# Attention on one core: ScalarE's copy of the output block behind the two high parts, in each second unit

## The chip, the cores and the metric

The kernel runs on one core of a Trainium2 chip. The metric is the device time of one execution in microseconds (us); lower is better. The engines are called by the profile's names: PE (TensorE's matmuls) and PEld (its weight loads), DVE (VectorE), ACT (ScalarE), POOL (GpSimd), SP (the queue that issues DMAs).

## The reference

Eight images of 512 channels and 1024 positions go through one layer: attention with eight heads over the normalised image, and then a mixture of 16 experts in which each expert picks its 128 best tokens of each image. Cut to what matters here:

```python
q, k, v = _proj(x, Wq, bq), _proj(x, Wk, bk), _proj(x, Wv, bv)
scores = jnp.einsum('bhnd,bhmd->bhnm', q, k) * scale
attn = jax.nn.softmax(scores, axis=-1)
out = jnp.einsum('bhnm,bhmd->bhnd', attn, v)
x = x + _proj(out, Wo, bo)
...
gating, index = jax.lax.top_k(affinity, k)
h = jax.nn.gelu(jnp.einsum('bekd,edh->bekh', x_in, w1) + b1)
x_e = jnp.einsum('bekh,ehd->bekd', h, w2) + b2
```

The change touches the attention alone.

## The kernel before, in words

All matmuls run in a 32-bit format whose operands are split in two: a **high part** (a copy that rounds) and a **low part** (the value less its high part), so a product is two or three matmuls.

In the attention the work of one image is cut into 64 **units** u: one head and 128 query rows each; two units make a **block** m of 256 rows (32 blocks an image, 4 a head). For a unit, PE makes the scores S (`scores`, line 1017), DVE takes their row maxima (`maximum`, line 826), ACT takes exponentials into `prob` (`exponentials`, line 585; a short second instruction of the same line reads the row sums, and it is this one that raises `exp_done`), PE turns the probabilities in two halves c = 0 and 1 into the two banks of `ring` (`turn_probs`, line 50), ACT copies each half to SBUF as the high part (`high_of_probs`, line 594), DVE makes the low part (line 901). When both units of a block are turned and split, PE multiplies the block with v in four parts of four matmuls (`product_with_v`, line 1070) into bank m % 2 of `O`, and raises `pv_done` at the end of the fourth. ACT copies that bank to `oHL` (`copy_output`, line 651) and raises `o_copied`; POOL adds the two halves up (lines 506 and 508) and, at the end of a head, multiplies by the inverse row sums (line 518).

Nothing is scheduled by a tool: each engine has its own instruction stream, in the order in which the Python loops emit it, and semaphores between them. The loops of all engines run over a step s from 3 to 63. In step s:

- PE: scores of unit s, then two parts of a block's product with a turned half between and after them. In an odd step s = 2m + 5 these are parts 0 and 1 of block m, in the even step after it parts 2 and 3. The turned halves are those of unit s - 2. At s = 15, 31 and 47 PE leaves the product out, and makes it in the step behind, where the next pair of heads is also projected (line 970).
- ACT: the exponentials of unit s - 1, and the two high parts of unit s - 2. In each even step from 8 on it also copies block (s - 8) / 2, whose product PE ended two steps earlier. In the steps 50, 52, 54, 55, 57 and 59 it makes a piece of the high part of the output as well (`high_of_output`, line 642).
- DVE: the maximum of unit s, and the low parts of unit s - 2.

Three waits tie ACT and PE around the change. The first part of block m overwrites the bank that block m - 2 left, so it waits for that block's copy; scores of unit s overwrite the S of unit s - 2, so they wait for its exponentials; and the first high part of an even unit overwrites the PT of the block two before, so it waits for that block's product:

```python
if m >= 2:                                     # product_with_v, part 0 (line 1066)
    pe.wait_ge(o_copied, b * BLOCKS + m - 1)
...
if s >= 2:                                     # scores (line 1014)
    pe.wait_ge(exp_done, j * UNITS + s - 1)
...
if u // 2 >= 2 and u % 2 == 0 and c == 0:      # high_of_probs (line 593)
    act.wait_ge(pv_done, j * BLOCKS + u // 2 - 1)
```

A turned half also waits for the low part that was made from its bank of `ring` one unit earlier.

Of the kernel before, what the change touches and what calls it, by code (L numbers as in the profile page):

```python
# [37 lines left out]
def ring_proj(p, r):  # L38

    return NT + 4 * p + (2 * (UP * p - 2) if p else 0) + r  # L40


def ring_probs(u, c):

    return NT + 4 * min(PAIRS, (u + 2) // UP + 1) + 2 * u + c
# [71 lines left out]
def attention(nc, x, wT, b_row, b_col, gate, out, n2_dram, aff_dram, ident, halves, best_a, pos_a,  # L117
# [9 lines left out]
    with ExitStack() as ctx:  # L127
# [164 lines left out]
        def piece(j):  # L292

            if j < EARLY:
                return j // 2, slice(j % 2 * 512, j % 2 * 512 + 512)
            return PAIRS - 1, slice((j - EARLY) * QC, (j - EARLY) * QC + QC)

        def norms_of_piece(j):

            return 2 * (j // 2) + 2 if j < EARLY else H - 1 + (j - EARLY) + 1  # L300
# [253 lines left out]
        def _(act):  # L554
            def root(n, count, tiles):

                act.wait_ge(ve_done[n], count + 1)
                nc.scalar.activation(std[:, n, tiles], ve[:, n, tiles], ACT.Sqrt).then_inc(std_done[n], 1)

            def high_of_norm(j, i):  # L560
                k = ring_norm(i)
                act.wait_ge(ring_filled, j * RING + k + 1)
                nc.scalar.activation(nT[:, 0, :, i * P:(i + 1) * P],
                                     ring[:, k % 2, :].rearrange("p (k t) -> p k t", k=KC),
                                     ACT.Copy).then_inc(ring_hi, 1)

            def high_of_v(j, i):
                act.wait_ge(v_sum, j * NT + i + 1)
                src = tok[:, i % 4, :].rearrange("p (a h d) -> p a h d", a=PAIRS, h=2)
                nc.scalar.activation(V[:, i, :, 0:4:3, :], src, ACT.Copy).then_inc(v_hi, 1)  # L570

            def high_of_proj(j, p, r0=0, r1=4):
                for r in range(r0, r1):
                    k = ring_proj(p, r)
                    act.wait_ge(ring_filled, j * RING + k + 1)
                    cols = slice((r % 2) * 512, (r % 2) * 512 + 512)
                    for odd in range(2):
                        rows = slice(D * odd, D * odd + D)
                        dst = kd[rows, odd, 0, cols] if r < 2 else qs[rows, odd, cols]
                        nc.scalar.activation(dst, ring[rows, k % 2, :], ACT.Identity,  # L580
                                             bias=bqk[rows, 1 - r // 2, p:p + 1]).then_inc(ring_hi if odd else even_hi, 1)

            def exponentials(j, s):
                act.wait_ge(max_done, j * UNITS + s + 1)
                nc.scalar.activation(prob[:, s % 2, :], S[:, s % 2, :], ACT.Exp, bias=nmax[:, s:s + 1],  # L585
                                     accum_out=rsum[:, s:s + 1]).then_inc(exp_done, 1)

            def high_of_probs(j, u):
                for c in range(2):
                    k = ring_probs(u, c)  # L590
                    act.wait_ge(ring_filled, j * RING + k + 1)
                    if u // 2 >= 2 and u % 2 == 0 and c == 0:
                        act.wait_ge(pv_done, j * BLOCKS + u // 2 - 1)
                    nc.scalar.activation(PT[:, 0, u // 2 % 2, 4 * c:4 * c + 4, u % 2 * P:u % 2 * P + P],  # L594
                                         ring[:, k % 2, :].rearrange("p (m q) -> p m q", m=4),
                                         ACT.Copy).then_inc(ring_hi, 1)
# [6 lines left out]
            def copy_affinities(j):  # L603
                for i in range(2):
                    act.wait_ge(affT_filled, j * 2 + i + 1)
                    nc.scalar.activation(affT[:, 512 * i:512 * i + 512], O[0:E, 1 - i, :], ACT.Copy
                                         ).then_inc(affT_copied, 1)
# [30 lines left out]
            def image(b, last):  # L638
                def high_of_output(j):
                    chunk, cols = piece(j)  # L640
                    act.wait_ge(o_norm, b * NORMS + norms_of_piece(j))
                    nc.scalar.activation(oS[:, 0, chunk, cols], oT[:, chunk, cols], ACT.Copy).then_inc(os_hi, 1)

                def copy_output(m):
                    act.wait_ge(pv_done, b * BLOCKS + m + 1)
                    if m >= BLOCKS - HEAD_BLOCKS:
                        cols = slice(m % HEAD_BLOCKS * QC, m % HEAD_BLOCKS * QC + QC)
                        nc.scalar.activation(Rs[D:2 * D, cols], O[D:2 * D, m % 2, QC:2 * QC], ACT.Copy)
                    if m >= 2:
                        act.wait_ge(o_sum, b * BLOCKS + m - 1)  # L650
                    nc.scalar.activation(oHL[:, m % 2, :], O[:, m % 2, 0:QC], ACT.Copy).then_inc(o_copied, 1)  # L651

                for s in range(3, UNITS + 1):

                    act.wait_ge(ring_filled, b * RING + ring_probs(s - 3, 1) + 1)
                    exponentials(b, s - 1)
                    if s < UNITS and s % UP == 0:
                        high_of_proj(b, s // UP)
                    if s >= 8 and s % 2 == 0:
                        copy_output((s - 8) // 2)  # L660
                    high_of_probs(b, s - 2)
                    if s == 3 and b > 0:
                        copy_affinities(b - 1)
                    if s in EARLY_AT:
                        high_of_output(EARLY_AT.index(s))
                high_of_probs(b, UNITS - 1)
                high_of_output(EARLY)
                copy_output(BLOCKS - 3)
                if not last:
                    root(0, b + 1, slice(0, NT))  # L670
                copy_output(BLOCKS - 2)
                high_of_output(EARLY + 1)
                copy_output(BLOCKS - 1)
                high_of_output(EARLY + 2)
                high_of_output(EARLY + 3)

                for kind, i in WRAP:
                    if kind == "root":
                        root(1, b * 2 + i, slice(4 * i, 4 * i + 4))
                        if last and i == 0:  # L680
                            for c in range(2 * KC):
                                if c == 0:
                                    act.wait_ge(pv_done, b * BLOCKS + BLOCKS)
                                    act.wait_ge(w1_first, 16)
                                if c == KC:
                                    act.wait_ge(w2_first, 16)
                                nc.scalar.activation(ws0[:, 0, c, :], wraw[:, c, :], ACT.Copy).then_inc(ws_hi_first, 1)
                    if kind == "norm" and not last:
                        high_of_norm(b + 1, i)
                    if kind == "v" and not last:  # L690
                        high_of_v(b + 1, i)
                nc.scalar.activation(unused[:, :], ones[:, 0:1], ACT.Exp)
                if not last:
                    high_of_proj(b + 1, 0, 0, 3)

                for i in range(NT):
                    if i == 2 and not last:
                        high_of_proj(b + 1, 0, 3, 4)

                    act.wait_ge(n2_filled, b * NT + i + 1)  # L700
                    nc.scalar.activation(n2T[:, i % 2, :, :], S4[:, 2 + i % 2, :].rearrange("p (k t) -> p k t", k=KC),
                                         ACT.Copy).then_inc(n2_copied, 1)
                if not last:
                    act.wait_ge(v_lo, b * NT + 2 * NT)
                    exponentials(b + 1, 0)
                act.wait_ge(soft, b * 5 + 2)
                nc.scalar.activation(lg[:, :, :], lg[:, :, :], ACT.Exp).then_inc(soft_exp, 1)
                if not last:
                    exponentials(b + 1, 1)
                    high_of_probs(b + 1, 0)  # L710
                if last:
                    copy_affinities(b)

            all_images(act, image)

        @block.vector
# [1103 lines left out]
```

## Time and profile before

| | |
|---|---|
| device time, three runs | 3112.73, 3101.38 and 3113.5 us (median 3112.73) |
| the profiled execution | 3101.2 us, of which the span from first to last instruction is 3099.1 |
| PE busy | 2991.5 us, 97% of the span |
| PEld busy | 2584.5 us, 83% |
| DVE busy | 2262.2 us, 73% |
| ACT busy | 1835.8 us, 59% |
| POOL busy | 1115.0 us, 36% |
| mean granted clock of TensorE | 0.988 of full speed |

Busy time is what an engine's own instructions take; the sequencer's waits and branches are not in it. A busy share is a mean over the whole program: the eight images of attention take the first 2300 us or so, and the experts the rest, where ACT and DVE have much less to do. Matmuls overlap in the array and their ends are modelled, so rows of PE overlap too, and what counts for PE's pace is the distance from start to start.

### The profile page before, as it was taken

How to read it: one execution, taken by the hardware profiler on the slowest of the kernel's cores; microseconds unless marked ns; L12 is line 12 of the kernel's file. 1: busy time of each engine (PE TensorE's matmuls, PEld its weight loads, DVE VectorE, ACT ScalarE, POOL GpSimd, SP SyncE). 2: the span in 40 equal slices, each digit the busy share in tenths (PEclk: the TensorE clock that was granted, in tenths of full speed). 3: DMA queues.
4: the chain of work that ended last, by engine and by line, in shares of the span. 5: the costliest groups of instructions: out<-in, count | busy, mean ns of one | idle time of the engine just before them, and what ended most of it. 6: DMA issues, size and time to landing. Idle time of an engine off the chain costs nothing. (4 is left out here: it accounts for less than half of the span.)

```text
span 3099.1 us, 49509 instructions
## 1 busy us (share of the span) xinstructions
PE 2991.5 (97%) x18052; PEld 2584.5 (83%) x18052; DVE 2262.2 (73%) x3547; ACT 1835.8 (59%) x3353; POOL 1115.0 (36%) x1127
## 2 busy tenths in 40 slices
PE   6999999999999999999999999999988999999998
PEld 4888888888888888888888888888877788888886
DVE  6888688668768886886887788778856565555653
ACT  4876678468848766784787477567743333333332
POOL 2225123412522252244135132513455443443443
PEclk9999999999999999999999999999979999999999
DMA  7122221321132232213212312321134565666563
GB/s 245 39 62 102 74 62 52 118 68 40 57 110 72 62 109 70 66 52 116 70 39 79 121 39 66 116 64 57 45 120 101 122 152 135 130 151 142 126 152 59
DMA packets 121619, 283.66 MB, mean 92 GB/s; under 512 B 22464, under 2 KB 30656, under 8 KB 110656
## 3 DMA queue, kind: packets, MB, share of 16 engines
q1 hardware_dynamic: 92736, 213.72, 21.1%
q0 software_dynamic: 28672, 67.13, 11.6%
q8 instruction: 133, 2.18, 0.3%
q14 instruction: 78, 0.64, 0.1%
HBM read 173.08 MB, written 74.15 MB: 80 GB/s over the span
## 5 line engine op out<-in xcount | busy, mean ns | idle before, releaser
L901 DVE TENSOR_TENSOR PT<-ring,PT 128x512 fp32r<-128x512 f32 x1024 | 662.0, 685 | 137.2 <-ACT PT L594 132.5
L1070 PE MATMUL O<-PT,V 128*128 128x256 f32 x4096 | 674.2, 290 | 0.0
L594 ACT ACTIVATE PT<-ring 128x512 fp32r<-128x512 f32 x1024 | 584.0, 601 | 148.3 <-PE O L1070 70.6
L826 DVE TENSOR_REDUCE nmax<-S 128x1 f32<-128x1024 f32 x512 | 619.8, 1211 | 37.2 <-PE S L1017 37.1
L1017 PE MATMUL S<-kd,qs 128*128 128x512 f32 x2048 | 597.9, 414 | 12.7 <-ACT prob L585 10.0
L1070 PEld LDWEIGHTS O<-PT,V 128*128 128x128 f32 x4096 | 576.9, 189 | 39.0
L585 ACT ACTIVATE prob<-S,nmax 128x1024 f32<-128x1024 f32 x512 | 573.2, 1120 | 48.7 <-DVE nmax L826 48.7
L506 POOL COPY oS<-oHL 64x256 f32<-64x256 f32 x256 | 100.5, 392 | 1235.1 <-ACT oHL L651 1227.8
L50 PE MATMUL ring<-ident,prob_words 128*128 128x128 f32 x4096 | 479.7, 241 | 25.9 <-DVE PT L901 21.3
L50 PEld LDWEIGHTS ring<-ident,prob_words 128*128 128x128 f32 x4096 | 423.1, 141 | 63.3 <-issue 51.6
L1017 PEld LDWEIGHTS S<-kd,qs 128*128 128x128 f32 x2048 | 346.6, 189 | 70.5 <-ACT prob L585 16.5
L970 PE MATMUL ring<-nT,wqk 128*128 128x512 f32 x1152 | 268.0, 392 | 4.8 <-DVE PT L901 4.8
L1374 POOL DMA_INDIRECT out_dram<-y,idxc x112 | 178.5, 1593 | 233.0 <-ACT y L1488 187.2
L970 PEld LDWEIGHTS ring<-nT,wqk 128*128 128x128 f32 x1152 | 214.3, 188 | 53.1 <-issue 9.0
L1474 ACT ACTIVATE hf<-p,b1s 128x512 f32<-128x512 f32 x128 | 88.3, 690 | 235.3 <-PE p L1702 232.6
L508 POOL TENSOR_TENSOR oT<-oHL,oS 64x256 f32<-64x256 f32 x256 | 187.9, 734 | 20.5
L1111 PE MATMUL S<-wo,nT 128*128 128x512 f32 x768 | 191.3, 398 | 0.0
L1730 PE MATMUL p<-V,PT 128*128 128x512 f32 x768 | 187.8, 396 | 0.0
L1730 PE MATMUL p<-ws,PT 128*128 128x512 f32 x768 | 186.9, 396 | 0.8 <-POOL PT L1413 0.8
L1702 PE MATMUL p<-xT,V 128*128 128x512 f32 x768 | 182.8, 398 | 4.7 <-DVE xT L1570 2.8
L970 PE MATMUL O<-PT,nT 128*128 128x512 f32 x768 | 185.1, 397 | 1.8 <-DVE prob L772 1.8
L1588 DVE TENSOR_TENSOR y<-p,b2s 128x512 f32<-128x512 f32 x128 | 88.4, 690 | 134.3 <-PE p L1730 134.2
(156 smaller groups left out, 4066.4 us busy)
## 6 DMA issues: line engine op xcount, KB each, us to landing
kd<-kd SPq DMA_DIRECT2D x128, 256.0 KB, 3.7
xt<-w_dram SPq DMA_DIRECT2D x32, 1024.0 KB, 8.0
wqk<-wqk_split SPq DMA_DIRECT2D x24, 1024.0 KB, 4.8
xt<-x_dram SPq DMA_DIRECT2D x16, 1024.0 KB, 7.4
Rs<-rinv_rows SPq DMA_DIRECT2D x56, 256.0 KB, 3.4
PT<-wv_split SPq DMA_DIRECT2D x7, 2048.0 KB, 8.1
oT<-x_dram SPq DMA_DIRECT2D x24, 512.0 KB, 3.6
out_dram<-oT SPq DMA_DIRECT2D x48, 256.0 KB, 8.1
```

The costliest lines, as they stand in the source:

```text
L50: return nc.tensor.transpose(out.bitcast(F32R), in_.bitcast(F32R), ident.bitcast(F32R))
L508: nc.gpsimd.tensor_tensor(oT[rows, pair, cols], oHL[rows, m % 2, :], oS2[rows, m % 2, :], ALU.add).then_inc(o_sum, 1)
L585: nc.scalar.activation(prob[:, s % 2, :], S[:, s % 2, :], ACT.Exp, bias=nmax[:, s:s + 1], accum_out=rsum[:, s:s + 1]).then_inc(exp_done, 1)
L594: nc.scalar.activation(PT[:, 0, u // 2 % 2, 4 * c:4 * c + 4, u % 2 * P:u % 2 * P + P], ring[:, k % 2, :].rearrange("p (m q) -> p m q", m=4 ...
L826: nc.vector.tensor_reduce(nmax[:, s:s + 1], S[:, s % 2, :], AX.X, ALU.max, negate=True).then_inc(max_done, 1)
L901: nc.vector.tensor_tensor(PT[:, 1, here[0], here[1], here[2]], ring[:, k % 2, :].rearrange("p (m q) -> p m q", m=4), PT[:, 0, here[0], her ...
L970: last_mm = nc.tensor.matmul(dst, l, r, start=(n == 0), stop=(n == len(pairs) - 1))
L1017: last_mm = nc.tensor.matmul(S[:, s % 2, 512 * m:512 * m + 512], qs[:, odd, i * P:(i + 1) * P], kd[:, odd, l, 512 * m:512 * m + 512], star ...
L1070: last_mm = nc.tensor.matmul(O[:, m % 2, 0:QC], V[:, t, head // 2, 2 * (head % 2):2 * (head % 2) + 2, :].rearrange("p h d -> p (h d)"), PT ...
L1111: last_mm = nc.tensor.matmul(S4[:, i % 4, :], oS[:, l, c, i * P:(i + 1) * P], wo[:, w, c, :], start=(c + n == 0), stop=(c == KC - 1 and n ...
L1702: last = nc.tensor.matmul(dst, l, r, start=(n == 0), stop=(n == len(pairs) - 1))
L1730: prod = nc.tensor.matmul(p2[:, j, :], hT[:, l, c, j * P:(j + 1) * P], ws[k][:, w, KC + c, :], start=(c + n == 0), stop=(c == KC - 1 and n ...
```

## The change

In an even step from 8 on, ACT makes the two high parts of unit s - 2 first and copies the output block behind them. The copy and the high parts are the same instructions as before, with the same waits.

```diff
@@ -656,9 +656,9 @@
                     exponentials(b, s - 1)
                     if s < UNITS and s % UP == 0:
                         high_of_proj(b, s // UP)
+                    high_of_probs(b, s - 2)
                     if s >= 8 and s % 2 == 0:
                         copy_output((s - 8) // 2)
-                    high_of_probs(b, s - 2)
                     if s == 3 and b > 0:
                         copy_affinities(b - 1)
                     if s in EARLY_AT:
```

The order of ACT in a plain pair of steps (s = 12 and 13 of the first image) before; a name in brackets is a semaphore that the instruction waits for:

```order
L585 ACTIVATE prob,rsum<-S,nmax 128x1024 [waits max_done,ring_filled]
L651 ACTIVATE oHL<-O 128x256 [waits o_sum,pv_done]
L594 ACTIVATE PT<-ring 128x4x128 [waits pv_done,ring_filled]
L594 ACTIVATE PT<-ring 128x4x128 [waits ring_filled]
L585 ACTIVATE prob,rsum<-S,nmax 128x1024 [waits max_done,ring_filled]
L594 ACTIVATE PT<-ring 128x4x128 [waits ring_filled] x2
```

and with the change:

```order
L585 ACTIVATE prob,rsum<-S,nmax 128x1024 [waits max_done,ring_filled]
L594 ACTIVATE PT<-ring 128x4x128 [waits pv_done,ring_filled]
L594 ACTIVATE PT<-ring 128x4x128 [waits ring_filled]
L651 ACTIVATE oHL<-O 128x256 [waits o_sum,pv_done]
L585 ACTIVATE prob,rsum<-S,nmax 128x1024 [waits max_done,ring_filled]
L594 ACTIVATE PT<-ring 128x4x128 [waits ring_filled] x2
```

The copy (L651) went from ahead of a high part that waits for `pv_done` to behind both, and stands right ahead of the next exponentials. At the step in which a new pair of heads is projected (s = 16), before:

```order
L580 ACTIVATE qs<-ring,bqk 64x512 [waits ring_filled]
L580 ACTIVATE qs<-ring,bqk 64x512
L651 ACTIVATE oHL<-O 128x256 [waits o_sum,pv_done]
L594 ACTIVATE PT<-ring 128x4x128 [waits pv_done,ring_filled]
L594 ACTIVATE PT<-ring 128x4x128 [waits ring_filled]
L585 ACTIVATE prob,rsum<-S,nmax 128x1024 [waits max_done,ring_filled]
```

and with the change:

```order
L580 ACTIVATE qs<-ring,bqk 64x512 [waits ring_filled]
L580 ACTIVATE qs<-ring,bqk 64x512
L594 ACTIVATE PT<-ring 128x4x128 [waits pv_done,ring_filled]
L594 ACTIVATE PT<-ring 128x4x128 [waits ring_filled]
L651 ACTIVATE oHL<-O 128x256 [waits o_sum,pv_done]
L585 ACTIVATE prob,rsum<-S,nmax 128x1024 [waits max_done,ring_filled]
```

Here too the copy changed places with the two high parts, and what stands around the three is as it was. PE's order is the same in both; in the odd step it is this, with the wait for the copy on the first matmul of the product:

```order
L1017 MATMUL S<-kd,qs 128x512 [waits exp_done]
L1017 MATMUL S<-kd,qs 128x512 x3
L1070 MATMUL O<-PT,V 128x256 [waits ring_lo,o_copied]
L1070 MATMUL O<-PT,V 128x256 x3
L50 MATMUL ring<-ident,prob_words 128x128 [waits ring_lo,exp_done]
```

Nothing moved there.

## Rows read from the trace of the kernel before

**Rows 1.** The page's first part: busy time, share of the span, instructions.

```profile
PE 2991.5 (97%) x18052; PEld 2584.5 (83%) x18052; DVE 2262.2 (73%) x3547; ACT 1835.8 (59%) x3353; POOL 1115.0 (36%) x1127
```

**Rows 2.** Groups by line: shapes, count, busy us, mean ns, idle before, releasers.

```profile
L594 ACT ACTIVATE PT<-ring 128x512 fp32r<-128x512 f32 x1024 | 584.0, 601 | 148.3 <-PE O L1070 70.6 <-PE ring L50 69.0 <-PE O L1084 7.5
```

**Rows 3.** A two-step period (load 208.88 to next): us, then busy PE, PEld, DVE, ACT, POOL.

```profile
208.88:214.10 5.22, 5.22 (x41) 4.88 (x40) 4.74 (x7) 4.62 (x10) 1.13 (x3) 1.00 0.00 0
```

**Rows 4.** Timeline of ACT in the period: start, length, instruction, idle before and releaser.

```profile
207.30 0.39 ACT L651 ACTIVATE oHL<-O 128x256 f32<-128x256 f32 x1
208.07 1.09 ACT L594 ACTIVATE PT<-ring 128x512 fp32r<-128x512 f32 x2 [0.39 <-PE O L1070]
209.05 1.12 ACT L585 ACTIVATE prob<-S,nmax 128x1024 f32<-128x1024 f32 x1
210.04 0.21 ACT L585 ACTIVATION_READ_ACCUMULATOR prob<-S,nmax 128x1 f32 x1
```

**Rows 5.** Timeline of PE in the period: parts 2 and 3, 0, a turn, the next scores.

```profile
207.27 0.71 PE L1070 MATMUL O<-PT,V 128*128 128x256 f32 x4
...
209.10 0.64 PE L1070 MATMUL O<-PT,V 128*128 128x256 f32 x4
209.58 0.47 PE L50 MATMUL ring<-ident,prob_words 128*128 128x128 f32 x4
```

**Rows 6.** Timeline of the weight loads in the period.

```profile
207.24 0.53 PEld L1070 LDWEIGHTS O<-PT,V 128*128 128x128 f32 x4
207.72 0.41 PEld L50 LDWEIGHTS ring<-ident,prob_words 128*128 128x128 f32 x4
...
208.88 0.65 PEld L1070 LDWEIGHTS O<-PT,V 128*128 128x128 f32 x4
209.51 0.40 PEld L50 LDWEIGHTS ring<-ident,prob_words 128*128 128x128 f32 x4
...
210.70 0.76 PEld L1017 LDWEIGHTS S<-kd,qs 128*128 128x128 f32 x4
```

**Rows 7.** Timeline, a later place where scores stand waiting for exponentials.

```profile
406.04 0.19 ACT L585 ACTIVATION_READ_ACCUMULATOR prob<-S,nmax 128x1 f32 x1
...
406.29 0.76 PEld L1017 LDWEIGHTS S<-kd,qs 128*128 128x128 f32 x4 [0.15 <-ACT prob L585]
406.29 1.19 PE L1017 MATMUL S<-kd,qs 128*128 128x512 f32 x4
```

**Rows 8.** Timeline of ACT and the weight load at s = 16 and 17.

```profile
402.20 0.39 ACT L651 ACTIVATE oHL<-O 128x256 f32<-128x256 f32 x1
402.49 0.59 ACT L594 ACTIVATE PT<-ring 128x512 fp32r<-128x512 f32 x1
403.71 0.60 ACT L594 ACTIVATE PT<-ring 128x512 fp32r<-128x512 f32 x1 [0.63 <-PE ring L50]
...
404.28 0.65 PEld L1070 LDWEIGHTS O<-PT,V 128*128 128x128 f32 x4
```

**Rows 9.** Timeline, s = 14 to 16: exponentials behind the high parts, the product's load.

```profile
386.75 1.12 ACT L585 ACTIVATE prob<-S,nmax 128x1024 f32<-128x1024 f32 x1
...
388.16 1.01 PEld L1070 LDWEIGHTS O<-PT,V 128*128 128x128 f32 x8
```

**Rows 10.** The six periods of s = 49 to 61: busy PE, PEld, DVE, ACT, POOL.

```profile
514.13:546.23 32.10, 32.06 (x242) 29.55 (x241) 29.20 (x40) 30.03 (x61) 18.17 (x20) 1.00 0.18 58
```

**Rows 11.** Timeline at s = 62 and 63: ACT, the product's load, PE's turns.

```profile
551.63 0.65 PEld L1070 LDWEIGHTS O<-PT,V 128*128 128x128 f32 x4
...
552.15 1.12 ACT L585 ACTIVATE prob<-S,nmax 128x1024 f32<-128x1024 f32 x1
...
552.65 0.51 PE L50 MATMUL ring<-ident,prob_words 128*128 128x128 f32 x4 [0.16 <-DVE PT L901]
...
554.98 0.51 PE L50 MATMUL ring<-ident,prob_words 128*128 128x128 f32 x4 [0.43 <-DVE PT L901]
```

**Rows 12.** Waits of PE: what it waited for, us in total, times, longest.

```profile
PE ring L50 <- DVE PT L901: 21.3, 61, 1.9
```

## Prediction

> **What bounds the kernel now.** First the page's busy shares: PE has 97% [rows 1], so the question is whether PE really goes from matmul to matmul. Then the windows: in a two-step period of the attention PE is busy for all of its 5.22 us, at full granted clock, against 4.74 for DVE and 4.62 for ACT [rows 3]. PE sets the pace there; ACT has 0.60 us to spare in a period, and an edit on ACT matters only if it makes PE wait or ends a wait of PE's.
>
> Then ACT's own timeline [rows 4]. The copy runs from 207.30 to 207.69, and then ACT is idle for 0.39 us, until 208.07. What ends this idle time is not the copy but the product with v: the group of all high parts names that releaser for 70.6 us [rows 2], and parts 2 and 3 of the running product end at 207.27 + 0.71 = 207.98 [rows 5], 0.09 before the high part starts. So the copy sits in a hole that is there anyway, and **the high parts can't start earlier by having the copy out of their way**.
>
> Last, who wants the copy. The first part of the next block's product waits for it. Its first weight load runs at 208.88 [rows 6], 1.19 us after the copy ended, so no view shows a wait for the copy. That is slack, not absence of a tie.
>
> **The change, part by part.** No instruction is added or removed, no DMA moves, and POOL's and SP's orders are the same. One copy of 0.39 us moves behind two high parts, in the even steps.
>
> *The copy.* The high parts still start at 208.07. The two take 209.05 - 208.07 = 0.98 us until the next ACT instruction starts [rows 4], so the copy starts at 209.05 and ends at 209.44. How long PE takes to go on after a release from ACT shows where scores stood waiting: row sums read at 406.04 + 0.19 = 406.23, weight load and matmul both at 406.29 [rows 7], so 0.06 us. PE's product then loads at 209.50 instead of 208.88: **0.62 us late at the load**.
>
> *How much of this PE really loses.* Before, the load ran ahead of its matmul by 0.22 us (208.88 and 209.10), because the array was still on the scores. A load that comes late has a free array: at part 2 the matmul follows 0.03 us after its load (207.24 and 207.27). So the matmul starts at 209.53, not 209.10: 0.43 late, the load's 0.62 less 0.19. One step further, from load to the turn's load it is 0.48 us behind a part 2 (207.24 to 207.72) and was 0.63 behind part 0 (208.88 to 209.51) [rows 5, 6]: 209.50 + 0.48 - 209.51 = 0.47 late. I take 0.45, between the two. Everything behind it on PE (the turn, part 1, the second turn, the scores) moves by as much, and PE has no idle time in the period to take it back.
>
> A rule that would say otherwise: the Trainium skill, in Perfetto Trace Analysis, Identifying the Most-Contended Engine, warns that TensorE's matmul busy share is no measure of its headroom, and wants the weight loads' busy share instead. By it PE has room here: in this period the loads are busy for 4.88 of 5.22 us [rows 3], not for all of it. Were that room usable, 0.34 of the 0.45 would come back. I hold that it isn't: no load of the period shows idle time ahead of it [rows 6], so what is free are slivers between loads that follow each other at the matmuls' pace, and a stall doesn't close them. It is a rival below.
>
> *The exponentials.* They now start behind the copy. A copy holds the next ACT instruction up by 402.49 - 402.20 = 0.29 us [rows 8], so they start at 209.34 and are told done 1.20 later (209.05 to 210.25) at 210.54. The scores want them at 210.70 before [rows 6], and at 211.15 with PE late by 0.45. No new wait: the cover is 0.6 us, and if it were gone PE would wait at the scores too. The two high parts of the odd step move by at most 0.29 and DVE's low parts with them; DVE has 0.48 us idle in a period [rows 3], so it follows PE.
>
> *How many blocks.* The copies of blocks 0 to 27 are the ones in question. In each image:
>
> - Three (blocks 3, 11, 19) have their consumer one step later: the copy would start where the exponentials do now, at 386.75, and end at 387.14; the load runs at 388.16 [rows 9]. Nothing.
> - Three (4, 12, 20) follow a projection. The second high part starts at 403.71, the copy half of 0.98 later at 404.20, ends at 404.59, the load comes at 404.65 instead of 404.28 [rows 8], 0.37 late, and its matmul 0.18. But in the same period PE's scores stood for 0.15 us before exponentials that the copy doesn't reach [rows 7]; what is left is 0.03. Nothing.
> - Fifteen (0 to 2, 5 to 10, 13 to 18) are plain: 15 x 0.45 = 6.75 us.
> - Six (21 to 26) lie where ACT also makes pieces of the output's high part and the period is longer already, 32.10 us for six [rows 10]. I take the new period as 5.22 + 0.45 = 5.67 there too, since the pieces run while PE works: 6 x 5.67 - 32.10 = 1.92 us.
> - One (27) would again start where the exponentials do, at 552.15, and end at 552.54; its load moves from 551.63 to 552.60. The matmul is late by 0.78 (0.97 less 0.19), and the turns behind it already stood for 0.16 and 0.43 [rows 11]: 0.2 us left.
>
> **Sum:** 6.75 + 1.92 + 0.2 = 8.9 us an image, 71 us in eight. The profiled execution took 3101.2 us (span 3099.1), so it would take 3172. Of the three runs shown two lie near 3113 and one with it near 3101; the middle of these two levels is 3107, and the forecast is 3107 + 71 = **3178 us**.
>
> *Bounds.* Least: the matmul follows the copy's end at once, 0.37 late: 15 x 0.37 + (6 x 5.59 - 32.10) = 7.0 an image, 56 in all, 3157 from the profiled execution. Most: the 0.62 of the load is lost whole: 15 x 0.62 + (6 x 5.84 - 32.10) + 0.97 + 3 x 0.18 = 13.7, 110 in all, 3211.
>
> **The rivals.**
>
> *The stall is taken back.* If the loads' idle time is room, 0.34 of each stall comes back: 15 x 0.11 = 1.7 us an image and nothing for the six longer periods, 13 us in all, 3114: within 0.5%, which is about what a measurement of this kernel can tell from no change. For it: the loads' 83% [rows 1]. Against: PE's matmuls leave nothing of the period free [rows 3], and no load has listed idle time ahead of it [rows 6].
>
> *Faster: the copy does hold the high parts.* At three places an image the copy stands between the projection and a high part with no idle time: 402.20, 402.49 [rows 8]. There the high part comes 0.29 us sooner, and with it DVE's low part, for which PE's turns stand 21.3 us in 61 places [rows 12]. If these waits all went and the late copy cost nothing, the time would be 3101 - 21 = 3080. It decides at one point: the copy must end before 208.82, so that the load at 208.88 is not touched. By the rows it ends at 209.44, so this needs the high part's wait for the product to be put down wrongly, and the releaser's row and the 0.09 us speak against that.
>
> *Slower still: PE needs more to go on.* If the first matmul behind the stall needs its whole weights first, about 0.2 us are added, and it is the upper bound: 3211. Likewise if the copy also waits for POOL's sum. Against: rows 7, where load and matmul start together.
>
> **How the numbers follow.** Forecast 0.74, slower still 0.13, taken back 0.08, faster 0.05. So slower by over 0.5% has 0.87, within 0.5% 0.08, faster 0.05. The range runs from the least bound on the lower level, with some room for a smaller cost in the six longer periods, to the most bound: 3148 to 3212 us. It leaves out the two cases on its low side, 0.13 together, and a little of the high end.
>
> **What would show it.** In the changed kernel's trace the loads of line 1070 should show idle time ended by ACT's copy, line 651, some 0.4 to 0.6 us in about 22 places an image; the plain period should be near 5.67 us; ACT's idle time before the first high part should stay and grow (0.39 plus the 0.39 of the copy), still ended by PE's product; the idle time before POOL's line 506 should still end with the copy. Wrong would be: no idle time on PE's loads, or waits of the scores for exponentials that come with it, or high parts that start sooner after the product than 0.09 us.

## The result, and the profile after

The changed kernel takes 3184.05 us (median of four runs, 3175.06 to 3188.49) against 3107.23 for the kernel before (four runs, 3101.38 to 3113.5): a ratio of 1.0263, 95% interval 1.0243 to 1.0284. It is 2.6% slower, about 77 us or 82, by medians or by the ratio. The forecast was 3178.

The page's busy shares answer to [rows 1]. PE is busy for 47 us more and its share went down:

```profile
PE 3038.2 (96%) x18052; PEld 2568.7 (81%) x18052; DVE 2286.4 (72%) x3547; ACT 1851.2 (58%) x3353; POOL 1117.5 (35%) x1127
```

The groups by line of the changed kernel (busy us, mean ns, then idle time before and what ended it). In the kernel before, the copy ended none of the idle time of the first two; the third answers to [rows 2]:

```profile
L1070 PE MATMUL O<-PT,V 128*128 128x256 f32 x4096 | 697.5, 296 | 41.8 <-ACT oHL L651 41.8
L1070 PEld LDWEIGHTS O<-PT,V 128*128 128x128 f32 x4096 | 561.2, 189 | 151.0 <-ACT oHL L651 130.3
L594 ACT ACTIVATE PT<-ring 128x512 fp32r<-128x512 f32 x1024 | 580.4, 599 | 222.1 <-PE O L1070 122.0 <-PE ring L50 78.4 <-PE O L1084 14.8
```

The view of one line, the copy's, lists who waited for it (us, times). Before, POOL stood there alone, with 1227.8 us in 209 waits:

```profile
  POOL oS L506: 1326.8, 216
  PEld O L1070: 130.3, 208
  PE O L1070: 41.8, 176
```

None of these sums is the loss. A load's idle time is counted from the end of the load ahead, and a load normally runs early, so 130.3 is too much; a matmul's is counted from the modelled end of the matmul ahead, which overlaps, so 41.8 is too little. What the change costs is read from start to start. This is a plain period, from one first load of a product to the next (columns as in [rows 3]):

```profile
204.94:210.65 5.71, 5.49 (x40) 4.80 (x40) 4.99 (x8) 4.74 (x10) 1.12 (x2) 1.00 0.02 2
```

It takes 5.71 us instead of 5.22, at full granted clock. The timelines of ACT, of the loads and of PE in it answer to [rows 4], [rows 6] and [rows 5]:

```profile
209.24 1.09 ACT L594 ACTIVATE PT<-ring 128x512 fp32r<-128x512 f32 x2 [0.69 <-PE O L1070]
210.21 0.39 ACT L651 ACTIVATE oHL<-O 128x256 f32<-128x256 f32 x1
210.47 1.13 ACT L585 ACTIVATE prob<-S,nmax 128x1024 f32<-128x1024 f32 x1
```

```profile
204.94 0.53 PEld L1070 LDWEIGHTS O<-PT,V 128*128 128x128 f32 x4 [0.66 <-ACT oHL L651]
205.41 0.42 PEld L50 LDWEIGHTS ring<-ident,prob_words 128*128 128x128 f32 x4
...
210.65 0.42 PEld L1070 LDWEIGHTS O<-PT,V 128*128 128x128 f32 x3 [0.65 <-ACT oHL L651]
```

```profile
204.94 0.74 PE L1070 MATMUL O<-PT,V 128*128 128x256 f32 x4 [0.21 <-ACT oHL L651]
...
208.43 0.71 PE L1070 MATMUL O<-PT,V 128*128 128x256 f32 x4
```

The chain closes on itself: the product ends at 208.43 + 0.71 = 209.14; the high parts start at 209.24 and take 0.97; the copy runs from 210.21 to 210.60; the next product loads at 210.65. The high parts start 0.10 us after the product, where it was 0.09 before: the copy out of their way brought them nothing, and ACT's idle time ahead of them only grew from 0.39 to 0.69.

### The profile page after: what moved, and what is told of

Same layout as the page of the kernel before. It is cut to its first block and busy times, and to the rows that moved or that the text cites. A ratio compares the mean times of both kernels' runs of the same rounds, so it can differ in the third digit from the quotient of the medians.

```text
span 3180.3 us, 49509 instructions
## 1 busy us (share of the span) xinstructions
PE 3038.2 (96%) x18052; PEld 2568.7 (81%) x18052; DVE 2286.4 (72%) x3547; ACT 1851.2 (58%) x3353; POOL 1117.5 (35%) x1127
## 5 line engine op out<-in xcount | busy, mean ns | idle before, releaser
L901 DVE TENSOR_TENSOR PT<-ring,PT 128x512 fp32r<-128x512 f32 x1024 | 677.6, 687 | 187.9 <-ACT PT L594 159.1
L1070 PE MATMUL O<-PT,V 128*128 128x256 f32 x4096 | 697.5, 296 | 41.8 <-ACT oHL L651 41.8
L1070 PEld LDWEIGHTS O<-PT,V 128*128 128x128 f32 x4096 | 561.2, 189 | 151.0 <-ACT oHL L651 130.3
```

The source lines that it names most:

```text
L901: nc.vector.tensor_tensor(PT[:, 1, here[0], here[1], here[2]], ring[:, k % 2, :].rearrange("p (m q) -> p m q", m=4), PT[:, 0, here[0], her ...
L1070: last_mm = nc.tensor.matmul(O[:, m % 2, 0:QC], V[:, t, head // 2, 2 * (head % 2):2 * (head % 2) + 2, :].rearrange("p h d -> p (h d)"), PT ...
```

## The experiments

Theory: PE's next product waits for the copy, and whatever the copy ends later than the load's old slack is lost, less some 0.19 us that the load used to run ahead. Rivals: the exponentials behind the copy are what comes late; or late copies are partly taken back. Each variant was timed against the kernel before, and its edit is shown against that kernel too, but for the last two, which change the first variant.

**The copy between the two high parts.** Moves the exponentials as far as the change does, the copy less. (`high_of_probs` takes the halves to copy as a third argument here.)

```diff
...
                     if s >= 8 and s % 2 == 0:
+                        high_of_probs(b, s - 2, (0,))
                         copy_output((s - 8) // 2)
-                    high_of_probs(b, s - 2)
+                        high_of_probs(b, s - 2, (1,))
+                    else:
+                        high_of_probs(b, s - 2)
```

> The copy stands between the two high parts of the even step. Theory (PE's product waits for the copy): the copy starts one high part after the first, 208.07 + 0.49 = 208.56, ends at 208.95, the product's load comes at 209.01 instead of 208.88 and its matmul at 209.04, before the 209.10 at which the array was free anyway: the matmul loses nothing, so 0 to 5 us over the kernel before, about 3107 to 3112. Rival (the exponentials behind the copy make the scores late): the exponentials start as late as in the change, 0.29 us later, so the loss is that of the change, about 75 us. Idle time before the product's loads that ends with the copy: at most 0.2 us each; and none listed on PE.

Measured: 3117.63 us, ratio 1.0045 (1.0026 to 1.0064). Most of the loss is gone with the exponentials as late as in the change, so they are not its main cause. A plain period is back:

```profile
134.48:139.71 5.23, 5.23 (x42) 4.80 (x40) 4.83 (x7) 4.56 (x10) 1.13 (x2) 1.00 0.01 3
```

But 14 us are left where 5 at most were expected. From first load to first load the median image is longer by about 0.27 us in each of three periods beside the pieces of the output, and by 0.61 in one behind the second projection. Later runs look for both.

**A second copy at the new place, the real one at the old.** Its input and output play no part in the result; it stands in images 0 to 3 alone.

```diff
                     high_of_probs(b, s - 2)
+                    if s >= 8 and s % 2 == 0 and b < HB:
+                        nc.scalar.activation(halves[:, 0:QC], bv_bc[:, 0:QC], ACT.Copy)
```

> The kernel before, copy at its old place, and in images 0 to 3 a second copy of the same size (a bias row into a buffer that nothing reads there) at the place to which the change moves the real one. Theory: the exponentials come 0.29 us later, are told done at 210.54 for scores that load at 210.70, and nothing waits: 0 to 4 us over the kernel before. Rival (late exponentials): half of the images lose what they lose in the change, about 38 us.

Measured: 3109.17 us, ratio 1.0014 (0.9995 to 1.0034): the theory's case. The run holds its own control, the images without the copy. Two windows, of the same period in image 1 (with) and image 5 (without):

```profile
521.32:527.04 5.72, 5.38 (x41) 4.93 (x40) 4.84 (x7) 5.35 (x12) 1.18 (x3) 1.00 0.17 49
1655.39:1660.82 5.43, 5.40 (x42) 4.93 (x40) 4.84 (x7) 5.05 (x11) 1.21 (x3) 1.00 0.14 48
```

In three periods of an image, those whose even step also holds a piece of the output, the extra copy costs 0.30 us; in a plain period it costs nothing (0.03 us at most, by medians). There the rival is right. The timelines of ACT and of PE in image 1 show the copy, the piece and the exponentials in a row, and scores (line 1019 here) that stand until the exponentials are told done at 523.31 + 0.21 = 523.52:

```profile
521.49 0.42 ACT L663 ACTIVATE halves<-bv_bc 128x256 f32<-128x256 f32 x1
521.79 0.63 ACT L642 ACTIVATE nT<-oT 128x512 fp32r<-128x512 f32 x1
522.31 1.12 ACT L585 ACTIVATE prob<-S,nmax 128x1024 f32<-128x1024 f32 x1
523.31 0.21 ACT L585 ACTIVATION_READ_ACCUMULATOR prob<-S,nmax 128x1 f32 x1
```

```profile
523.66 1.16 PE L1019 MATMUL S<-kd,qs 128*128 128x512 f32 x4 [0.34 <-ACT prob L585]
```

**The copy still later, behind the odd step's exponentials.** A larger dose.

```diff
-                    if s >= 8 and s % 2 == 0:
-                        copy_output((s - 8) // 2)
+                    if s >= 9 and s % 2 == 1:
+                        copy_output((s - 9) // 2)
                     high_of_probs(b, s - 2)
+                    if s == UNITS:
+                        copy_output((s - 8) // 2)
```

> The copy goes one place further, behind the exponentials of the odd step. Theory: it starts at 210.13, 1.08 us later than in the change, and the loss grows with it: about 1.5 us in each of the 15 plain blocks, 1.4 in the six longer periods, 2.1 in the three blocks behind a projection (whose copy now waits for exponentials that wait for a maximum), 1.3 at the last: 38 us an image, 300 in all, about 3400. Rival (late exponentials): these stand ahead of the copy again, so nothing is lost against the kernel before, or a few us for later high parts.

Measured: 3473.27 us, ratio 1.1177 (1.1138 to 1.1216), 366 us more. The loads' waits for the copy, and a plain period:

```profile
PEld O L1072 <- ACT oHL L651: 385.6, 208, 3.2
```

```profile
144.09:150.88 6.79, 5.48 (x40) 4.79 (x40) 4.93 (x7) 4.75 (x9) 1.12 (x2) 1.00 0.00 0
```

A plain period is 1.57 us longer than before, at full granted clock, where 1.5 was expected. The surplus over 300 us is for the larger part not the copy's. In this variant's profile the granted clock fell to 0.50, the lower level (1.2 GHz), for a part of 26 of these periods; in the changed kernel's it did so in none. Here is the same period, from block 6 to block 7, with such a stretch (image 0) and without (image 1); the granted clock stands behind POOL's column:

```profile
129.01:137.29 8.28, 6.96 (x40) 6.06 (x41) 4.70 (x8) 4.75 (x9) 3.66 (x4) 0.79 0.10 32
462.96:469.76 6.80, 5.49 (x40) 4.79 (x40) 4.55 (x8) 4.75 (x9) 3.68 (x4) 1.00 0.10 33
```

So a stretch costs 1.1 to 1.5 us, and all 26 some 37, an estimate from such pairs. They often fall behind a projection. Without them a projection costs 1.9 us, where 2.1 was taken, and some 20 us are left, mainly in the plain periods and in the three beside the pieces (1.9 each instead of 1.4).

**The copy earlier, ahead of the even step's exponentials.**

```diff
+                    if s >= 8 and s % 2 == 0:
+                        copy_output((s - 8) // 2)
                     exponentials(b, s - 1)
...
-                    if s >= 8 and s % 2 == 0:
-                        copy_output((s - 8) // 2)
                     high_of_probs(b, s - 2)
```

> The copy goes ahead of the exponentials of the even step, one place earlier than before. Theory: the high parts' wait for the product (0.39 us of idle time on ACT) takes up the 0.29 us by which the exponentials move, and the product's load finds its copy done earlier still: no change, within 5 us. The three places behind a projection get their high part up to 0.29 us sooner, at most 7 us less in all. Rival (late exponentials cost): 15 or more us slower.

Measured: 3101.41 us, ratio 0.9997 (0.998 to 1.0014). No change: an earlier copy has no taker. The interval alone would allow 6 us less; in the trace the three periods behind a projection, where a high part comes sooner, are 0.04 to 0.07 us shorter, about 1 us in all.

**The change in the fifteen plain blocks alone.**

```diff
+                    behind = 8 <= s < 48 and s % UP in range(2, UP - 2, 2)
-                    if s >= 8 and s % 2 == 0:
+                    if s >= 8 and s % 2 == 0 and not behind:
                         copy_output((s - 8) // 2)
                     high_of_probs(b, s - 2)
+                    if behind:
+                        copy_output((s - 8) // 2)
```

> The change in the fifteen plain blocks of an image alone (0 to 2, 5 to 10, 13 to 18). Theory (each late copy costs PE a fixed stall that nothing takes back): 15 x 0.47 us as the changed kernel's periods show, 7.1 an image, 57 in all, 1.8%. Rival (the stalls are partly taken back later in the image, or the loss sits elsewhere): clearly less than 40, or a period near 5.22 again.

Measured: 3164.2 us, ratio 1.0195 (1.0161 to 1.0229), about 60 us (50 to 71). The period is that of the change:

```profile
135.31:141.02 5.71, 5.49 (x40) 4.80 (x40) 4.94 (x7) 4.75 (x10) 1.13 (x2) 1.00 0.01 3
```

**The change in the six blocks beside the output's pieces alone.** The same edit with `behind` for the even steps from 50 to 60.

> The change in blocks 21 to 26 alone, where ACT also makes pieces of the output. Theory (the two delays there, of the product by the copy and of the scores by the exponentials behind it, overlap, and the longer of them counts): periods of 5.71 us against 5.24 to 5.43, 2.2 us an image, 18 in all, 0.6%. If the two added up, the first three periods would be 5.43 + 0.47 + 0.30 = 6.2 us, and the loss 3.5 an image, 28 in all.

Measured: 3116.82 us, ratio 1.004 (1.0024 to 1.0056), 7 to 17 us. The timing is a little under the 18 expected; the profile has 2.2 to 2.3 us an image, as expected, with periods of 5.70 and not 6.2. This one is in image 1, with a piece of the output in it:

```profile
528.42:534.12 5.70, 5.49 (x40) 4.79 (x40) 4.84 (x7) 5.05 (x11) 1.12 (x2) 1.00 0.18 49
```

So the two delays overlap: while PE stands for the copy, the exponentials behind it catch up.

**The change at the projections alone.** `behind` for the steps 14, 16, 30, 32, 46 and 48.

> The change at the projections alone (blocks 3, 4, 11, 12, 19, 20). Theory: the copies of 3, 11 and 19 still end a microsecond ahead of their product; those of 4, 12 and 20 make the product's load 0.4 us late, of which PE takes all back because its scores stood for exponentials there anyway: 0 to 4 us, no change. Rival (every late copy costs the same): 24 x 0.47 = 11 us.

Measured: 3106.75 us, ratio 1.0007 (0.9989 to 1.0025): no change, although 24 loads wait for the copy as listed:

```profile
PEld O L1073 <- ACT oHL L651: 9.5, 24, 0.4
```

These 9.5 us cost nothing: the distance between the loads grows by 0.36 us at one and shrinks by 0.30 to 0.44 at the next, and over an image the periods add up to what they were before. PE had stood for exponentials behind these places anyway.

**What the variant with the copy between had left.** Copy at its old place in the steps 34, 50, 52 and 54, then in 32, 50, 52 and 54.

```diff
-                    if s >= 8 and s % 2 == 0:
+                    if s >= 8 and s % 2 == 0 and s not in (34, 50, 52, 54):
```

> The copy between the two high parts, but at its old place in the steps 34, 50, 52 and 54. Theory: those four steps held all that the plain variant lost (0.61, 0.27, 0.28 and 0.27 us an image): back to the kernel before, within 5 us. Rival (the loss was spread over all blocks): 10 us or more are left.

Measured: 3112.54 us, ratio 1.0026 (1.0006 to 1.0045), some 8 us left where 5 at most were expected. The three periods of 0.27 were back to 0.1 at most; the 0.6 stayed, spread over two periods, so step 34 was the wrong place. What was long there is a small DVE instruction in step 32. In the variant with the copy between, the timelines of DVE and of POOL:

```profile
463.65 0.75 DVE L739 TENSOR_SCALAR ve<-mv 128x8 f32<-128x8 f32 x1
```

```profile
463.62 0.74 POOL L508 TENSOR_TENSOR oT<-oHL,oS 64x256 f32<-64x256 f32 x1
```

and in the kernel before, the same two (there line 736):

```profile
458.20 0.26 DVE L736 TENSOR_SCALAR ve<-mv 128x8 f32<-128x8 f32 x1
```

```profile
457.70 0.73 POOL L508 TENSOR_TENSOR oT<-oHL,oS 64x256 f32<-64x256 f32 x1
```

> The copy between the two high parts, but at its old place in the steps 32, 50, 52 and 54 (34 was the wrong step: the small DVE instruction of line 736, which stretches from 0.17 or 0.26 us to 0.75 beside POOL's sum, stands at step 32). Theory: with POOL's sum back at its old time that instruction takes 0.26 again, its period is that of the kernel before, and what is left is 0.1 to 0.3 us an image: within 5 us of the kernel before. Rival (something else in these periods): the 0.6 us an image stay, 4 us and more over the variant with 34.

Measured: 3108.38 us, ratio 1.0014 (0.9998 to 1.0031), and the instruction takes 0.24 us again:

```profile
458.82 0.24 DVE L741 TENSOR_SCALAR ve<-mv 128x8 f32<-128x8 f32 x1
```

An image is some 0.45 us longer than before (0.1 to 0.3 were expected), 4 us in all, and within the interval the theory's expectation of the first variant holds with these four steps taken out.

## Why the prediction was right, and where a step missed

**The mechanism held.** The high parts start 0.10 us after the product, before 0.09, so nothing was gained; the product's first load comes late behind the copy, and PE's period grows. The dose shows that the tie is the cause. In plain blocks, with the load's idle time before it (some 0.04 is there always) and the growth of the period: copy at the old place 0.04 and 0; between the high parts 0.16 and 0.01; in the change 0.65 and 0.47 to 0.49; behind the exponentials 1.74 and 1.57. What is lost is the lateness less 0.17 us, close to the 0.19 that was taken.

**The terms of the sum.** In the changed kernel's trace the median image is 9.9 us longer from the first load of its first product to the first load of its last, against the 8.9 of the forecast; between images nothing was added. That is 79 us in eight.

- Plain blocks: 0.47 to 0.49 each, taken 0.45. The choice between 0.43 (at the first matmul) and 0.47 (one step further) should have gone to the later one, because PE is also slower out of the stall: the first matmul is only 0.39 late (208.43 to 210.65, before 207.27 to 209.10), but from it to the turn's first matmul it took 0.58 us (204.94 to 205.52) and before 0.48 (209.10 to 209.58). By the periods this term is 15 x 0.48 x 8 = 57 us, where the forecast had 54; the timing of this term alone, 50 to 71 us, can't tell the two apart.
- The six longer periods: 5.70 to 5.71 us each, taken 5.67; 2.1 to 2.3 us an image, taken 1.92.
- Blocks behind a projection and the three ahead of one: 0, as taken.
- Block 27, with block 28: about 0.3, taken 0.2. The forecast counted the copies of blocks 0 to 27. But ACT's loop, unlike PE's, has a step 64, in which the change moves the copy of block 28 too; the load of block 30 waits 0.39 us for it. Such waits are listed 26 times an image, not 22.

So the largest mis-sized term is the stall of one plain block, by 0.03 us or 6%; all terms that missed were too small.

**The exponentials.** The step that said "No new wait" is true of the plain periods and was too broad. Beside the pieces of the output the cover was nothing: 0.30 us of extra ACT work made each of three periods 0.30 longer. In the change this did not show, since there PE stands for the copy at the same time, and the longer delay alone counts. That the term of the six periods came out near all the same was luck: the forecast had not reckoned with this second delay, nor with its being hidden.

**ACT's idle time** was to grow by 0.39 and grew by 0.30. A copy holds up the next ACT instruction for 0.26 to 0.29 us, which the working had used elsewhere; 0.39 is its length.

**The rivals.** That the stall is taken back fell: the loads' busy share of a plain period went from 4.88 of 5.22 to 4.80 of 5.71 us, so the free time between loads was there and none of it was used. The Trainium skill (Perfetto Trace Analysis, Identifying the Most-Contended Engine) judges TensorE's headroom by the loads' busy share, among others; in these periods none of that headroom took a stall back. That the copy had held the high parts fell in the plain blocks with the 0.10 us. Behind the projections the first high part does come sooner, but ACT then stands 0.91 us instead of 0.63 before the second one, until PE's turn, and the change there alone gained nothing. That PE needs its whole weights first fell too: load and matmul start together at 204.94.

## What to carry to other kernels

A slot in which an engine stands waiting is free for other work; the same work behind the wait is paid by whoever needs its result, even if that engine has time to spare (0.60 us of each 5.22 here). A view of waits shows only ties that bite, so before moving an instruction look for the semaphore that it raises and for the slack of the one who waits (here 1.19 us). And measure a stall from start to start of the engine that sets the pace: idle times listed before loads (130 us) and before matmuls (42 us) lay on either side of the 80 us lost, and 9.5 us of listed waits at the projections cost nothing.

## What the runs showed of the hardware that was not expected

**A small DVE instruction stood for a POOL instruction.** DVE's 128x8 addition (line 736 before) takes 0.17 us where POOL is idle, and beside POOL's sum it ended some 0.03 us after it each time: 0.26 us when the sum began 0.5 us earlier, 0.75 when the two began together. The Trainium skill says in SBUF — State Buffer, Who interferes with whom, that VectorE and GpSimd share a port pair which one instruction holds to its end, and that a tensor_scalar can ask for it; these rows agree, and a copy moved on ACT cost 0.6 us an image in this way, because it moved POOL's sum. In the last image, which has no such addition at this place, the period beside it was 0.08 us longer and not 0.6.

**TensorE's clock fell in stretches in which PE was busy throughout.** Three windows of the changed kernel: between images 1 and 2, the stretch ahead of it, and then the same work between images 2 and 3 (busy PE, PEld, DVE, ACT, POOL, then the granted clock):

```profile
633.20:646.90 13.70, 13.70 (x90) 12.21 (x89) 6.00 (x8) 8.46 (x15) 0.10 (x1) 1.00 0.31 78
646.90:660.60 13.70, 13.70 (x62) 12.82 (x62) 2.77 (x4) 3.30 (x6) 0.00 (x0) 0.50 0.00 0
```

```profile
938.20:951.90 13.70, 13.70 (x112) 12.85 (x111) 4.29 (x7) 6.83 (x12) 0.00 (x0) 1.00 0.07 21
```

PE was busy throughout and ran 62 matmuls at the lower level (1.2 GHz) where it ran 112 at the upper (2.4 GHz). From the first load of an image's last product to that of the next image's first it took 82.2 us there and 76.2 elsewhere. The profiled executions have such a stretch (10 to 14 us at the lower level) at none to two of the seven places between images, the variant with the copy behind the exponentials aside, at 4 to 6 us each; the 12 us between the runs of 3101 and 3113 us before is what two of them cost. That variant had five, and its 26 short ones in periods in which PE stood for the copy. What sets either off was not tried.
